# Attention units that start with their longest query chunk, and a shorter allowance for the shift rows

**Trace summary.** The page is one execution under the profiler, slowest core; times in us unless marked ns, Lnnn a source line. Parts: engine busy times, 40 slices in busy tenths (PEclk is TensorE's granted clock), DMA queues, the critical chain, the costliest instruction groups (busy, mean ns, idle before and its releaser), DMA issues. The chain is left out here.

```text
span 1751.5 us, 33080 instructions
## 1 busy us (share of the span) xinstructions
PE 1531.3 (87%) x12052; PEld 812.0 (46%) x12052; DVE 1160.6 (66%) x3278; ACT 897.7 (51%) x1274; POOL 448.6 (26%) x649
## 2 busy tenths in 40 slices
PE   7995989899999999999999958625888868888998
PEld 5541333334333333433333316314777745666776
DVE  3755889688888888888888407832555567111775
ACT  2430446566666666666667752413666535211453
POOL 2472536342221021212212123276000002700011
PEclk9995789999999999999999988857999978999899
DMA  8368422533415141340521125339667600785011
GB/s 306 114 200 229 133 99 99 134 106 78 128 39 121 61 99 58 72 117 33 105 83 39 58 82 166 149 106 135 86 74 70 76 7 25 278 296 190 13 37 49
DMA packets 108370, 190.54 MB, mean 109 GB/s; under 512 B 27789, under 2 KB 76685, under 8 KB 102965
## 3 DMA queue, kind: packets, MB, share of 16 engines
q1 hardware_dynamic: 88740, 113.28, 27.8%
q0 software_dynamic: 16816, 71.54, 12.3%
q10 hardware_dynamic: 2656, 3.62, 0.6%
HBM read 107.48 MB, written 80.80 MB: 107 GB/s over the span
## 5 line engine op out<-in xcount | busy, mean ns | idle before, releaser
L998 ACT ACTIVATE at_pr<-ps 128x1024 f32<-128x1024 f32 (+3 forms) x640 | 541.1, 893 | 282.7 <-PE ps L960 280.6
L1034 DVE TENSOR_REDUCE at_mx<-ps 128x1 f32<-128x512 f32 x768 | 482.6, 684 | 67.8 <-PE ps L900 66.4
L960 PE MATMUL ps<-bq,bk 64*128 64x512 f16 (+3 forms) x1280 | 290.1, 346 | 0.0
L1031 DVE CUSTOM_DVE_ANT_0 at_seen<-ps,later 128x384 bf16<-128x384 f32 (+3 forms) x512 | 229.3, 487 | 23.8 <-PE ps L900 21.8
L817 POOL TENSOR_SCALAR_AFFINE_SELECT at_pr<-at_pr 128x256 f32<-128x256 f32 x256 | 102.1, 406 | 426.1 <-ACT at_pr L998 423.5
L956 PE MATMUL ps<-sqk 64*128 64x512 f16 (+3 forms) x1280 | 208.1, 348 | 0.5 <-ACT at_pr L998 0.5
L956 PE MATMUL ps<-at_sqk 64*128 64x512 f16 (+3 forms) x1280 | 201.1, 346 | 0.8 <-ACT at_pr L998 0.6
L900 PE MATMUL ps<-sqk 64*128 64x512 f16 (+3 forms) x640 | 179.0, 376 | 22.6 <-PEq L540 11.4
L900 PE MATMUL ps<-at_sqk 64*128 64x512 f16 (+3 forms) x640 | 167.4, 352 | 1.0 <-DVE at_mx L1034 0.4
L938 PE MATMUL ps<-at_pr,at_vl 128*32 128x512 f32 (+3 forms) x1280 | 151.5, 545 | 7.6 <-POOL at_pr L817 7.4
L938 PE MATMUL ps<-at_pr,vl 128*32 128x512 f32 (+3 forms) x1280 | 150.2, 541 | 0.0
(11 more groups left out here) (295 smaller groups left out, 2249.9 us busy)
## 6 DMA issues: line engine op xcount, KB each, us to landing
d_rows<-at_nil POOLq DMA_DIRECT2D x31, 1064.5 KB
mi_tz<-d_z SPq DMA_DIRECT2D x32, 1024.0 KB, 7.0
ex_xr<-d_rows SPq DMA_DIRECT2D x39, 256.0 KB, 7.3
d_va<-st_va SPq DMA_DIRECT2D x8, 1024.0 KB, 4.3
d_o<-at_oc POOLq DMA_DIRECT2D x32, 256.0 KB, 2.3
at_pw<-in_w POOLq DMA_DIRECT2D x24, 256.0 KB, 3.5
d_w<-at_ph POOLq DMA_DIRECT2D x24, 256.0 KB, 2.4
exw<-d_w SPq DMA_DIRECT2D x8, 768.0 KB, 14.5
```

The lines of the kernel that those rows point to most:

```text
L960: ins = pe.matmul(ps[:, 2 * f + r, off:CH], g.bk[half[r], b, k], g.bq[half[r], b, q], start=False, stop=True)
L998: act.activation(pr[:, n % 2, f, :, off:CH], ps[:, 2 * f:2 * f + 2, off:CH], ACT.Exp, scale=INV_SCALE).then_inc(exp_done[f], 1)
L1031: ins = dve.tensor_tensor_reduce(seen[:, turn, r, 0:n], src, g.later[:, CH - n:CH], 1.0, LOWEST, ALU.add, ALU.max, dst)
L1034: ins = dve.tensor_reduce(dst, src, AX.X, ALU.max)
```

**Old kernel.**

- median of 3 runs: 1752.52 us (1752.01 to 1753.23)
- the profiled execution: 1753.23 us, span 1751.5 us
- busy in the span: TensorE 87%, VectorE 66%, ScalarE 51%, GpSimd 26%
- attention steps: from about 191 to 1034 us of the span
- first exponential of unit 0's chunks 2 and 3: 194.52 and 238.76 us
- first exponential of unit 1's chunks 2 and 3: 312.20 and 352.35 us
- granted TensorE clock, mean: 0.932 of full speed

**Computes.**

```
scores = jnp.einsum('bqhd,bkhd->bhqk', q, k)
scores = scores + jnp.einsum('bqr,bkr->bqk', q_rope, k_rope)[:, None]
scores = scores / scale
causal = jnp.triu(jnp.ones((Tt, Tt), dtype=bool), k=1)
scores = jnp.where(causal[None, None], -jnp.inf, scores)
w = jax.nn.softmax(scores, axis=-1)
attn = jnp.einsum('bhqk,bkhd->bqhd', w, v).reshape(Bb, Tt, D_MODEL)
return attn @ W_o
```

**Change tried.** Unit 0 keeps the chunk order 2, 3, 1, 0. Units 1 to 7 take 3, 2, 1, 0, and with them everything that is derived from the order: steps, maxima, stores, fills, splits and masks. `FETCH` goes from 6500 to 5400 ns in the plan. No computation is added or left out.

```diff
     NU = NG * NB
-    ORDER = [[2, 3, 1, 0]] * NU
+    OPENING, FALLING = [2, 3, 1, 0], [3, 2, 1, 0]
+    ORDER = [OPENING] + [FALLING] * (NU - 1)
     STEPS = [attn_steps(o) for o in ORDER]
...
-    HEAD_STEP, AHEAD, FETCH, SLACK = 6, 2, 6500, 100
+    HEAD_STEP, AHEAD, FETCH, SLACK = 6, 2, 5400, 100
```

**Forecast.** TensorE was taken to set the attention stage's pace, leaving only gaps near the start to win. Mask stall 3.5, half clock 1.5 and filler 1.1 gave 6 us: 1752.5 - 6 = 1746.5 us, range 1740 to 1754.

**Effect.** The edit cost 0.59% of the run time.

The kernel became slower: 1761.22 us against 1751.76 us of before measured beside it (medians of 12 runs each), a ratio of 1.0059 with a 95% interval of 1.0039 to 1.0080. The profiled execution has a span of 1759.8 us against 1751.5 us. The attention steps, from the first exponential to the last output move, took 847.1 us against 839.9 us (1044.2 - 197.1 and 1034.4 - 194.5). What lies ahead of them and behind them is the same code: 2.6 us more ahead (197.1 against 194.5) and 1.5 us less behind (715.6 against 717.1), in one profiled execution of each.

A forecast was written before the change was run, and what follows sets the result against it.

The forecast's parts named there:

- nothing is lost elsewhere, since the shift rows land just in time: At unit starts: unit 1's turn near 302 against a start at 311.5, so nothing is removed from the 6 us gain.
- The 11 us put down for 16 more reductions: VectorE before unit 1's start: 16 more reductions needed with chunk 3 first, about 11 us.
- The strongest way to slower: Seven unit starts: late shift rows, TensorE waits about 1 us each at half clock, mask stall stays; 1760 us; slower: 0.12.
- The mask stall in unit 1: TensorE's 6.04 us wait for GpSimd's mask: masks due about 11.5 us later, so about 3.5 us won.
- 1.5 us of slow clock: Around unit 1's mask stall: 1 to 1.5 us more won from work at half clock, summed as 1.5.
- the second fill: GpSimd in unit 1: chunk 3 first brings another fill, some 4 us of transfer, reducing the stall won.
- The fourth split: GpSimd in unit 1: chunk 3 first brings one more split, 3.9 us, reducing the stall won.
- The shift rows at unit 0's chunk 3: Between turn and first scores of this chunk: the shorter allowance drops about 1.1 us of filler.
- the stage's first chunk: Start of the stage: the same filler drop happens, but VectorE's work ahead of chunk 3 takes it back.
- The steady stage is paced by TensorE: Mid-stage: TensorE busy 99.69 of 100 us, VectorE 87, ScalarE 67, so reordering the same steps can gain little.

**Why the prediction was wrong.**

It forecast 6 us faster; the measured change was 9.5 us slower.

**The main cause.** With chunk 3, the longest, first in every unit from 1 on, 64 reductions of VectorE instead of 48 must be done before a unit starts. Behind them come the turn, in which TensorE transposes the maxima, and the copy of the result as shift rows. The static plan has this turn only in step 38 of 40 of the unit before (step 29 before the change), reckons that the shift rows then need 5.4 us, finds 3.7 us of wait at each start of units 2 to 7, and fills it with seven maxima. The first scores stand behind this filler in TensorE's instructions, and the filler runs at VectorE's pace, while the rows land 3.5 us after they are written. ScalarE idled 4.8 to 5.4 us at these six starts against about 1 us, and units 2 to 6 took 105.4 to 106.2 us instead of 102.9 to 103.4, 2.8 us more in the mean. With the allowance cut from 5400 to 3000 ns and the order kept, the same units took 103.2 to 103.8 us, and the kernel took the time of before (ratio 1.0004, 0.9983 to 1.0024): of 2.8 us a start, 2.4 had come with the filler. That the turn must be late, too, is shown from the other side. With 16 of 160 reductions a unit left out, so that the rows were written 24 us ahead of unit 2's first exponential, chunk 3 first in all units took the same time as chunk 3 first in unit 1 alone (1709.55 and 1708.15 us, 4 runs each), where without this cut the two lay about 13 us apart. The cut also lightens VectorE, which the run with 3000 ns doesn't. The allowance by itself did nothing: in the old order 5400 ns gave a ratio of 0.9994 (0.9965 to 1.0024), and the new order lost with the old 6500 ns as well (1.0072, 1.0049 to 1.0096).

**The step that failed: nothing is lost elsewhere, since the shift rows land just in time.** The forecast reckoned this for unit 1 alone, with the turn near 302 and the start at 311.5, and put the other starts at nothing. In unit 1 that was nearly so: the rows were written at 305.7, in an execution whose stage began 2.6 us later, and its first exponential had idled 1.6 us (1.2 before). But unit 1 was the wrong sample. VectorE had worked ahead for it while TensorE stood in unit 0's two gaps; with these gaps shortened by the allowance of 3000 ns its rows came 114.0 us after the stage's first exponential instead of 108.6, and ScalarE idled 6.06 us at its start. In the units that follow, the rows of unit 2 were written 22.0 us ahead of its first scores before, and after only 2.65 us ahead of the moment when TensorE ran out of other work (411.63 and 414.28), less than the 3.5 us of their transfer. The 11 us put down for 16 more reductions are their bare run time, 16 x 0.684 us. The plan also spreads them: about four a step of chunk 3's, of which three quarters cover a full 512 keys, where chunk 2's ran at six a step in stretches, so 64 reductions in 17.5 steps instead of 48 in 11. A reckoning over one steady unit would have shown it.

**The strongest way to slower named the place of the loss, and half of its parts.** It had late shift rows at the start of each unit, about 1 us of waiting and half clock in each of seven, the mask stall staying, and 1760 us in all. The late rows alone are worth about that: with the allowance of 3000 ns 0.9 us passed from the end of unit 1's last multiplication to the first scores. The filler that made it 2.8 us was not in it, the slow clock came at three of six starts, and the mask stall went, so that the nearness of 1760 to the measured 1761.22 us is in part luck. It got too small a chance, 0.12 for any slower outcome.

**The mask stall in unit 1: right in kind, too small in size.** Forecast were 3.5 us of the stall and 1.5 us of slow clock. The whole of it went: TensorE's wait of 6.04 us for GpSimd did not come back, and ScalarE's idle time of 8.35 us there became 0.63 to 1 us. Unit 1 became some 8 us shorter. The mis-sized term is the second fill, put at 4 us: it lengthened GpSimd's wait for the weight tile by 1.3 us, from 8.93 to 10.25. The fourth split was sized rightly, at 3.9 us. The stretch around the old stall had a granted clock of 0.67, a mixture of its two levels 1.2 and 2.4 GHz, and shows 1.00 after.

**The shift rows at unit 0's chunk 3: right at the place, not shown to be worth it.** The shorter allowance was to take 1.1 us of filler from between the turn and the scores of this chunk; the way took 6.47 us instead of 7.86, so 1.4 us less, and unit 0 became 2.0 us shorter. But with the shorter allowance in the old order the way from turn to scores shrank too, to 6.82 us, and unit 0 took 119.5 us as before. At the stage's first chunk nothing was won, though for another reason than forecast: there the rows were written at 187.11 and the first scores, at 193.84, had waited 0.74 us for them, so at the end the transfer and not the filler held them.

**The steady stage is paced by TensorE: right, and the reason that the loss counts nearly in full.** No later slack takes up what is lost at a start. The gain of 8 us in unit 1 and 2 us in unit 0 stands against some 17 us at six starts. The granted clock adds to it at some of them: 0.77, 0.82 and 0.82 in 5 us around the starts of units 2, 5 and 7, 1.00 at those of units 3, 4 and 6. Behind the lower values TensorE ran at 1.2 GHz for a stretch (0.50 from 417 to 420 us), ScalarE idled 5.41 us instead of 4.77, and the units that hold the starts of 5 and 7 lost 3.1 and 3.3 us instead of 2.5. The Trainium skill, "TensorE: Matmul & The Clock Gate", section "What's actually happening", says that the gate follows how busy the array has lately been. The rows agree in part: TensorE was busy 3.6 to 3.9 of 5 us at these starts and 4.6 to 4.95 at the same places before, where the clock stayed at 1.00, but the same filler (the eight maxima ahead of units 2 and 3 start at the same distances, within 0.02 us) was followed by the lower clock in one case and not in the other.

The Trainium skill, "DMA: Bandwidth & Descriptors", section "Anatomy of one DMA — SWDGE (gpsimd) path", gives about 2 us of fixed cost to a transfer issued by GpSimd, most of it the receipt. GpSimd's stores of 256 KB took 2.3 us from issue to landing here (median of 32), near the 2.6 us that an estimate from that page's fixed cost and rate gives; no run splits off the receipt. The shift rows go another way: SyncE took 2.42 us to issue their four transfers of 1 KB, and the scores ran 1.1 us after the last issue ended. So of the 3.5 us from the written rows to their use, more than half is the issuing.

**What to carry to other kernels.**

When work is planned ahead of a deadline, look for the lead of the steady state and not of the first unit: how long before its use each result is ready, and how much of that the change takes. Filler put into an expected wait becomes the wait itself when its pace is another engine's and the estimate is too long; the waiting engine then looks busy, and the idle time shows one engine further on. So an allowance for a transfer should be read from the trace (here 3.5 us at most starts against 5.4 and 6.5 in the plan), and an order should be judged only after that. Where the filler keeps another engine working ahead, as in unit 0's gaps, cutting it moves a later result back: one allowance for all places gives away at one what it wins at the other.

**What the runs showed of the hardware that was not expected.**

The time from the written shift rows to their use was not the same everywhere, where the end of it was a wait for the transfer itself. At the starts of units 1 and 2, with the allowance of 3000 ns, it was 3.5 us, the DMA engines nearly idle at unit 2 (a share of 0.03 from 414.4 to 418 us). At the stage's first chunk it was 6.3 us there and 6.7 us in the changed kernel, with a share of 0.71 and 0.66 from 187 to 194 us; 1.0 us of the difference is the issuing of the four transfers, 3.42 to 3.44 us instead of 2.42. That the load is the cause was not tested. And a second fill of 1 MB ahead of a weight tile on GpSimd's queue lengthened the wait for the tile by 1.3 us, where with a single fill it already was 8.93 us; what set this landing was not looked into.
